# Node stage of a feed-forward layer: norms ahead of the activations, router dot products on VectorE, four parts between groups, the choice beside groups two and three

### What is the reference?

```python
# layer 2 of 4; x is (6250, 256) and comes out of a graph-attention layer,
# h + relu(h_s + aggregated messages)
def _L0_ffn_ref(x, attention_mask, wr, br, w1, b1, w2, b2):     # H = 1024
    weights = (jnp.einsum('bsd,do->bso', x, wr) + br)[..., 0]   # the router
    k = max(1, int(0.5 * s)); kk = k - 1
    _, idx = jax.lax.top_k(weights, k)
    sel_idx = idx[:, :kk]
    sel = jnp.take_along_axis(x, sel_idx[:, :, None], axis=1)
    h = jax.nn.gelu(jnp.einsum('bkd,dh->bkh', sel, w1) + b1)
    y = jnp.einsum('bkh,hd->bkd', h, w2) + b2
    y = y * jnp.take_along_axis(weights, sel_idx, axis=1)[..., None]
    processed = jnp.zeros_like(x).at[batch_idx, sel_idx].set(y)
    return processed + x
```

### What does the change do?

TensorE does four parts between groups instead of two (`SLOT`), so 36 instead of 18 before the choice. ScalarE writes the norms of group i in the middle of those parts and copies group i out of PSUM after them. The router's product leaves TensorE (two products with one column for each block): VectorE multiplies each row block by the weights and sums it, before the norm is applied, and the norm is applied to the 50 sums at the end. Four groups (`KNOWN`) instead of three have their outputs taken before the gates are known: groups 0 and 1 in the node phase, 2 and 3 beside the choice. The sort's merge phases lie beside groups 4 to 6 instead of 3 to 5. The search's counts lie beside groups 7 and 8 instead of 6 to 8, with 30 instead of 25 of the 50 on VectorE.

```diff
+VP = 6                       # of 10 counts, those of VectorE (before: PU // 2 = 5)
...
-    KNOWN = 3
+    KNOWN = 4
+    SLOT = 4
...
-    wr = s.sb("wr", [P, 2])
+    wr = s.sb("wr", [P, D])
...
             def add_nodes(i):
...
-                v.sem_inc(hs_read, 1)
...
+                for j in range(SUPER):
+                    n = i * SUPER + j
+                    ln.mark(v.tensor_tensor_reduce(hr[z][:, j, :], g.x[:, n, :], wr[:], 1.0, 0.0, ALU.mult, ALU.add,
+                                                   dots[:, n:n + 1]))
+                ln.settle()
+                v.sem_inc(hs_read, 1)
+            def weights():
+                ln.mark(v.tensor_reduce(wsum[:], wr[:], AX.X, ALU.add))
+                ln.link(v.tensor_tensor(dots[:], dots[:], g.rstd[:], ALU.mult))
+                ln.link(v.scalar_tensor_tensor(out=wgt[:], in0=shift[:], scalar=wsum[:], in1=dots[:], op0=ALU.mult, op1=ALU.add))
+                ln.link(v.tensor_scalar(wgt[:], wgt[:], br[:], None, ALU.add))
...
-            for i, places in ((6, (0,)), (7, (1, 2)), (8, (3, 4))):
...
+            for j in range(SUPER):
+                for _ in range(3):
+                    next(work)
+                finish_output(7, j)
+            lookup.place(v, ln, 0)
+            lookup.place(v, ln, 1)
+            for j in range(SUPER):
+                for _ in range(3):
+                    next(work)
+                finish_output(8, j)
+            for k in range(2, 5):
+                lookup.place(v, ln, k)
...
             def turn(i):
...
-                pe.wait_ge(copied, (i + 1) * SUPER)
-                for j in range(SUPER):
-                    b = i * SUPER + j
-                    for k in range(2):
-                        ins = pe.matmul(pw[:, b:b + 1], xnt[:, i, k, j * P:(j + 1) * P], wr[:, k:k + 1],
-                                        start=(k == 0), stop=(k == 1))
-                ins.then_inc(weighed, 1)
             def hide(i, c):
                 for z in range(2):
+                    if c == 0 and z == 0:
+                        pe.wait_ge(copied, (i + 1) * SUPER)
...
             for i in range(1, turns):
-                go(2)
+                go(SLOT)
                 turn(i)
...
+            # ScalarE: norm(i) and copies(i), before one function
             for i in range(1, turns):
+                go(SLOT // 2)
                 norm(i)
+                go(SLOT - SLOT // 2)
+                copies(i)
```

More of the change, by code:

```diff
@@ L469, in by_vector @@
     def by_vector(self, k):
-        return range(k * PU, k * PU + PU // 2)
+        return range(k * PU, k * PU + VP)
     def by_scalar(self, k):
-        return range(k * PU + PU // 2, (k + 1) * PU)
+        return range(k * PU + VP, (k + 1) * PU)
     def ids(self, v, ln):
@@ L513, in count @@
     def count(self, v, ln, b):
-        n = b // PU * (PU // 2) + b % PU
+        n = b // PU * VP + b % PU
         if n >= 2:
@@ L521, in sign @@
         act.wait_ge(self.held, 1)
-        n = k * (PU // 2) + b % (PU // 2)
+        n = k * (PU - VP) + b % PU - VP
         if n:
@@ L528, in place @@
     def place(self, v, ln, k):
-        now, signs = slice(k * PU, (k + 1) * PU), slice(k * PU + PU // 2, (k + 1) * PU)
-        v.wait_ge(self.signed, (k + 1) * (PU // 2))
+        now, signs = slice(k * PU, (k + 1) * PU), slice(k * PU + VP, (k + 1) * PU)
+        v.wait_ge(self.signed, (k + 1) * (PU - VP))
         ln.settle()
@@ L1335, in first_ffn @@
     mv = s.sb("mv", [P, 3, SUPER])
-    wr = s.sb("wr", [P, 2])
-    br = s.sb("br", [P, 1])
+    wr = s.sb("wr", [P, D])
+    br, wsum = s.sb("br", [P, 1]), s.sb("wsum", [P, 1])
+    dots = s.sb("dots", [P, NB])
     std, shift, twice, wgt, chosen, gates, mask, key, sure = (s.sb(n, [P, NB]) for n in (
@@ L1350, in first_ffn @@
     small = s.ps("small")
-    pw, pc = small[:, 0:NB], small[:, NB:NB + WAYS]
-    w_got, rows_read, hs_read, var_ready, std_ready, stats_ready, normed, turned, copied, weighed, doubled = (s.sem(x) for x in (
-        "w_got", "rows_read", "hs_read", "var_ready", "std_ready", "stats_ready", "normed", "turned", "copied", "weighed", "doubled"))
+    pc = small[:, 0:WAYS]
+    w_got, rows_read, hs_read, var_ready, std_ready, stats_ready, normed, turned, copied, doubled = (s.sem(x) for x in (
+        "w_got", "rows_read", "hs_read", "var_ready", "std_ready", "stats_ready", "normed", "turned", "copied", "doubled"))
     counted, summed, hidden, acted, out_ready, out_read, dve = (s.sem(x) for x in (
@@ L1366, in _ @@
         def _(sp):
-            with nc.allow_non_contiguous_dma("two weights for a lane"):
-                sp.dma_start(wr[:], g.ins["L0_ffn_wr"].rearrange("(k p) o -> p (k o)", p=P)).then_inc(w_got, 16)
+            sp.dma_start(wr[:], g.ins["L0_ffn_wr"].rearrange("n o -> (n o)").partition_broadcast(P)).then_inc(w_got, 16)
             sp.dma_start(br[:], g.ins["L0_ffn_br"].partition_broadcast(P)).then_inc(w_got, 16)
@@ L1426, in add_nodes @@
                                        op0=ALU.mult, op1=ALU.add).then_inc(var_ready, 1)
+                if i == 0:
+                    v.wait_ge(w_got, 32)
+                for j in range(SUPER):
[9 more added lines that the diff above has]
+                ln.link(v.tensor_scalar(wgt[:], wgt[:], br[:], None, ALU.add))
             def scales(i):
@@ L1460, in beside_choice @@
             def beside_choice():
+                for j in range(SUPER):
+                    output(2, j)
+                    yield
                 sort.take(0)
@@ L1463, in beside_choice @@
                 sort.stage(8)
-                yield
-                for j in range(SUPER):
-                    output(1, j)
-                    yield
                 sort.stage(4)
@@ L1474, in beside_choice @@
                 yield
-                yield
-                for j in range(3):
-                    output(2, j)
+                for j in range(SUPER):
+                    output(3, j)
                     yield
@@ L1526, in merge_phase @@
             def merge_phase(i):
-                j = i + 1
+                j = i - KNOWN + first + 1
                 lanes = list(range(phases[j] - sort.bits_j - 1, -1, -1))
-                sort.take(2 * (i - 2))
+                sort.take(2 * (i - KNOWN + 1))
                 for b in lanes[:2]:
@@ L1537, in merge_phase @@
                 finish_output(i, 2)
-                sort.take(2 * (i - 2) + 1)
+                sort.take(2 * (i - KNOWN + 1) + 1)
                 for b in range(sort.bits_j - 1, -1, -1):
@@ L1564, in _ @@
                     v.wait_ge(got, 64)
-                if i == 6:
+                if i == 4:
                     output(0, 0)
                     output(0, 1)
-                if i == 7:
+                if i == 5:
                     output(0, 2)
                     output(0, 3)
+                    output(0, 4)
+                if i == 7:
+                    output(1, 0)
+                    output(1, 1)
                 if i == 8:
-                    output(0, 4)
+                    output(1, 2)
+                    output(1, 3)
+                    output(1, 4)
             scales(turns - 1)
-            v.wait_ge(w_got, 32)
-            v.wait_ge(weighed, turns)
-            ln.link(v.tensor_scalar(wgt[:], pw, br[:], None, ALU.add))
+            weights()
             choose(beside_choice())
-            output(2, 3)
             sort.take(1)
-            output(2, 4)
             for b in range(sort.bits_j - 1, -1, -1):
@@ L1585, in _ @@
                 gate_output(n // SUPER, n % SUPER)
-            for i in range(KNOWN, 6):
+            for i in range(KNOWN, KNOWN + 3):
                 merge_phase(i)
-                next_phase(i + 2)
+                next_phase(i - KNOWN + first + 2)
             lookup.take_firsts(v, ln)
             work = counts()
-            for i, places in ((6, (0,)), (7, (1, 2)), (8, (3, 4))):
[L1592 to L1600, removed]
+            for j in range(SUPER):
+                for _ in range(3):
[3 more added lines that the diff above has]
+            lookup.place(v, ln, 1)
+            for j in range(SUPER):
+                for _ in range(3):
+                    next(work)
+                finish_output(8, j)
+            assert next(work, None) is None
+            for k in range(2, 5):
+                lookup.place(v, ln, k)
             for j in range(SUPER):
@@ L1674, in pick @@
                 pe.matmul(pc[:, 0:n], g.ones[:], cnt[:, 0:n], start=True, stop=True).then_inc(summed, 1)
-            pe.wait_ge(w_got, 32)
             turn(0)
@@ L1679, in _ @@
             for i in range(1, turns):
-                go(2)
+                go(SLOT)
                 turn(i)
+            pe.wait_ge(copied, NB)
             sort.transpose(pe, 0)
[L1683 to L1687, removed]
+            for m in range(5):
                 go(1)
                 pick(m)
-            for m in range(7, 10):
+            for m in range(5, 9):
                 go(2)
```

(45 more changed lines are left out.)

### What did one profiled run look like?

The page is one execution under the profiler, slowest core; times in us unless marked ns, Lnnn a source line. Parts: engine busy times, 40 slices in busy tenths (PEclk is TensorE's granted clock), DMA queues, the critical chain, the costliest instruction groups (busy, mean ns, idle before and its releaser), DMA issues. The chain is left out here.

```text
span 4970.0 us, 45446 instructions
## 1 busy us (share of the span) xinstructions
PE 2328.1 (47%) x8846; PEld 1733.1 (35%) x8846; DVE 2992.1 (60%) x9040; ACT 1820.7 (37%) x5848; POOL 3016.6 (61%) x3012
## 2 busy tenths in 40 slices
PE   0521121211279997555555554046666666666200
PEld 0311111111157773344444443035544444444100
DVE  8568878877534756688888888654222222222228
ACT  2144434343334241477777777012222222222000
POOL 4477777777410033677777776516777777777730
PEclk9955555555568998555555555566888888788555
DMA  2278888888538002566666665121112221221116
GB/s 94 70 284 307 308 298 310 307 301 310 189 130 342 9 27 91 177 223 223 221 215 225 219 213 178 47 66 34 41 40 41 45 40 40 40 41 41 30 51 220
DMA packets 248060, 756.80 MB, mean 152 GB/s; under 512 B 72498, under 2 KB 140140, under 8 KB 218156
## 3 DMA queue, kind: packets, MB, share of 16 engines
q1 hardware_dynamic: 111324, 501.39, 26.4%
q0 software_dynamic: 121776, 239.79, 18.0%
q10 hardware_dynamic: 14752, 13.51, 0.9%
HBM read 469.12 MB, written 285.37 MB: 152 GB/s over the span
## 5 line engine op out<-in xcount | busy, mean ns | idle before, releaser
L2340 POOL DMA_INDIRECT x1l_ge<-rtable,x1e_src x1024 | 981.6, 959 | 327.9 <-issue 311.4
L1973 POOL DMA_INDIRECT g1e_kv<-kvtable,g_src x782 | 823.9, 1054 | 242.9 <-issue 236.1
L1088 POOL DMA_INDIRECT g0e_zg<-ztable,g_src x782 | 792.7, 1014 | 243.5 <-issue 238.0
L2045 ACT ACTIVATE g1e_kv<-g1e_kv 128x32 f32<-128x32 f32 x3128 | 690.1, 315 | 0.0
L1999 PE MATMUL g1e_pe<-g_wedge,g1e_eat 64*128 64x128 f32 x1564 | 414.9, 439 | 446.1 <-DVE g1e_kv L2082 424.5
L1999 PEld LDWEIGHTS g1e_pe<-g_wedge,g1e_eat 64*128 64x128 f32 x1564 | 350.2, 324 | 530.4 <-issue 522.1
L2475 PE MATMUL x1l_ph<-x1l_xt,x1r_w 128*128 128x320 f32 x1280 | 382.8, 459 | 234.0 <-ACT x1l_ht L2519 233.4
L1197 PE MATMUL g0e_pt<-g0e_dg,g0e_xn 128*128 128x128 f32 x200 | 59.9, 454 | 755.6 <-ACT g0e_dg L1226 726.3
L1177 DVE SCALAR_TENSOR_TENSOR g0e_ob<-g0e_ob,g0e_wd,g0e_zg 128x256 f32<-128x256 f32 x782 | 381.8, 488 | 42.4 <-ACT g0e_zg L1257 15.9
L2475 PEld LDWEIGHTS x1l_ph<-x1l_xt,x1r_w 128*128 128x128 f32 x1280 | 257.5, 203 | 351.3 <-ACT x1l_ht L2519 243.6
L2485 PE MATMUL x1l_py<-x1r_w,x1l_ht 128*128 128x256 f32 x1600 | 367.1, 390 | 25.7 <-DVE x1l_yb L2391 25.7
(11 more groups left out here) (453 smaller groups left out, 5060.1 us busy)
## 6 DMA issues: line engine op xcount, KB each, us to landing
gat_sums<-g0e_ob SPq DMA_DIRECT2D x46, 2193.0 KB, 8.4
g0e_ea<-in_edge_attr SPq DMA_DIRECT2D x46, 2176.0 KB, 14.5
msg_sums<-g1e_ob SPq DMA_DIRECT2D x46, 1156.0 KB, 4.5
qfirst<-f_zero SPq DMA_DIRECT2D x46, 1088.0 KB, 27.4
g1e_qd<-qfirst SPq DMA_DIRECT2D x46, 1088.0 KB, 5.4
expert_outputs<-x1l_yb SPq DMA_DIRECT2D x40, 640.0 KB, 3.0
x1g_y<-expert_outputs SPq DMA_DIRECT2D x10, 2560.0 KB, 9.6
g1e_ea<-in_edge_attr SPq DMA_DIRECT2D x46, 544.0 KB, 6.8
```

Of the source, the lines that this page charges most:

```text
L1088: pool.indirect_dma_start(zg[h][:, k, :], None, ztable, bass.IndirectOffsetOnAxis(ap=g.src[:, col:col + 1], axis=0)).then_inc(z_got[h], 16)
L1973: pool.indirect_dma_start(kv[t % KV][:, k, 0:2 * MSG], None, kvtable, bass.IndirectOffsetOnAxis(ap=g.src[:, col:col + 1], axis=0)).then_in ...
L2045: ins = act.activation(vv, vv, ACT.Copy, scale=kv[t % KV][:, k, 2 * MSG + a:2 * MSG + a + 1])
L2340: pool.indirect_dma_start(ge[k][:, c, :], None, table, bass.IndirectOffsetOnAxis(ap=src[:, col:col + 1], axis=0)).then_inc(got[k], 16)
```

### How fast was the old version?

| what | value |
|---|---|
| median of 3 runs | 4981.67 us (4980.15 to 4983.91) |
| the profiled execution's own time | 4971.7 us |
| its span | 4970.0 us |
| granted TensorE clock, mean of the span | 0.662 |
| first norm of the stage, last product of the stage, last VectorE work of the stage | 1345 us, 1857 us, 1868 us |
| busy in the span: PE, DVE, ACT, POOL | 2328.1, 2992.1, 1820.7, 3016.6 us |

### What did the forecast say?

Prediction: ScalarE and TensorE alternate in the node phase, then TensorE is the limit and sets the stage's end. Terms -45, -20 and +6 were written as -57 us, giving 4925 us, between 4895 and 4952.

### Faster or slower?

Faster: a run takes 1.1% less time than it did.

The changed kernel takes 4928.38 us, median of 4 runs (4923.74 to 4932.16), beside 4982.79 us of the kernel before (4 runs, 4980.15 to 4984.2): ratio 0.9891, 95% interval 0.9874 to 0.9908, 54.4 us less. Forecast were 4925 us.

What follows compares the result with a forecast made beforehand.

Steps and rivals of the forecast that it cites:

- 13 hide and 5 down parts, about 45 us, leave the stretch in which TensorE is the limit: TensorE-bound stretch of some 321 us: 13 x 2.15 + 5 x 3.5, about 45 us, move into the node phase.
- the node phase goes from 190 to about 167 us: Node phase: about 18 us a group instead of 20, mixed clock near 0.75, so 167 us instead of 190.
- norms beside the products instead of before them help the node phase: Node phase: norms run beside products instead of before them; no size of its own, inside the -20 us.
- the tail gives 6 us back: Tail: 30 late gathers instead of 20, 37 us; stage ends about 17 us after the last product, not 11: +6.
- -45, -20 and +6: Forecast terms in us: -45 from the TensorE-bound stretch, -20 for the node phase, +6 for the tail.
- What would have made the kernel slower: Node phase at half clock, 26 us a group, late counts and gathers 20 us more: near 4995 us; slower 0.04.

### Why was the prediction right, and where its account was not?

The stage has four pieces here: the time up to its first norm; the node phase, in which ten groups of rows are normalised and transposed, with some parts of the feed-forward product between two groups; the stretch in which TensorE does the rest of the parts and is the limit; and the tail, from its last product to the next layer. A hide part is a piece of the first product with its GELU, a down part a piece of the second.

**The main cause of the 54 us is that the router's dot products left TensorE.** They stood in line with everything else in the node phase: 20 one-column instructions a group, 44.3 us in all. With the row sums on VectorE alone, and the rest of the kernel before untouched, the node phase went from 190.9 to 145.9 us and the kernel from 4979.9 to 4937.6 us, ratio 0.9914 (0.9898 to 0.9931). TensorE's busy time in the node phase fell by 44.7 us (137.7 to 93.0), its idle time stayed (53.2 and 52.9 us). VectorE takes the sums almost for nothing: about 0.50 us a block of 128 rows, in a node phase in which it is busy 87 us of 164. Everything else in the change together adds a difference of 10.3 us to that in the profiles (the next layer begins at 1818.4 instead of 1828.7 us). Of this rest, only the place of the norms and the release of the last gathers were changed by themselves; the four parts between groups, the fourth group of early outputs and the new places of the sort and the counts were measured only together.

Why one column cost so much: each of these instructions loads a 128 by 128 operand first, and the trace shows both busy alike, 43.4 us of operand loading beside 44.3 us of product. That the load sets the price is read from this; no run turned the two operands round. The Trainium skill, page "TensorE: Matmul & The Clock Gate", section "LDWEIGHTS (loading the stationary operand)", says that such a load goes by its columns, P / 1.2 ns, which for 128 columns gives an estimate of 107 ns. The trace comes near it at a granted clock of 1.00, where an instruction took 2.39/20 = 0.12 us; at 0.50, the clock of these products in the kernel before, it took 4.42/20 = 0.22 us, twice that figure, and there the measurement decides.

**Step: 13 hide and 5 down parts, about 45 us, leave the stretch in which TensorE is the limit.** Right in mechanism, a little large: 320.7 to 279.8 us, 40.9 us. TensorE's busy time there fell by 44.6 us (315.95 to 271.33); the rest was lost again in waits, as it stood idle 8.5 us there instead of 4.7 us. One down part alone waited 4.5 us for VectorE, which had sort stages and 20 gated sums in a row to finish first.

**Step: the node phase goes from 190 to about 167 us.** Measured 164.5. The forecast was composed of about 18 us a group at a clock of 0.75; the trace has 17.8 us a group on average, from 12.3 to 23.5 us, at a clock of 0.85. The result is the net of two effects that the prediction did not take apart. The row sums alone give -45.0 us. The 18 more parts, with the rest of the change, then cost 18.6 us (145.9 to 164.5), for about 45 us of work at full clock: TensorE's idle time falls by 14.8 us (52.9 to 38.1) and its busy time rises by 33.4 us only (93.0 to 126.4), as the granted clock is 0.85 instead of 0.72.

**Step: norms beside the products instead of before them help the node phase. This step failed.** With the norms of eight of the nine groups put back behind the four parts the kernel took 4930.4 us beside 4928.4 us, and the node phase 163.3 us beside 164.5. ScalarE's two table loads and five norms, some 6 us, keep TensorE waiting either way: 35.9 us of waits in the node phase with the norms ahead, for free PSUM buffers above all, and 36.7 us with them in line, above all for the normalised rows and their transposed copies. No number of the prediction hung on this step alone, which is why the total stood. Whether the order counts with two parts between the groups, no run shows.

**Step: the tail gives 6 us back.** Mis-sized: VectorE's last instruction begins 19.7 us after the last product instead of 11.3, so 8.4 us, and the next layer starts another 1.1 us later behind it, 9.5 us in all (16.3 to 25.8). The 30 late gathers are the cause: with those of two block groups released when their own counts are ready, the tail was 16.3 us again, and the 1.1 us were gone with them; by what way the gathers cause these stays open. The estimate let the gathers begin with TensorE's last group, 29 us before its end. They begin 24.5 us before it: TensorE takes 31.1 us for that group, but VectorE, with three counts of 1.2 us between outputs, is 5.6 us behind it with group 8, and prepares the gathers for another 1 us. They take 39.5 us where the estimate had 37.

**Not in the prediction:** the first norm comes 3.0 us later. VectorE does the row sums of group 0 before it passes on that group's scales: from its last work on the variance to the scales it needs 5.0 us instead of 2.9, so 2.1 us of the three. The rest lies in the gathered sums: VectorE starts on them 1.0 us later than in the kernel before. It does so 16.5 to 17.6 us after clearing the tile `f_zero` in all four profiles with row sums, and 15.4 us after it in both without; why is open.

**The sum.** The prediction added -45, -20 and +6 and wrote -57; exactly that is -59, and its own node phase of 167 us would have made the middle term -23. Measured in pieces it is -40.9 - 26.4 + 9.5 + 3.0 = -54.8 us (-54.7 before rounding), and -54.4 us by the medians. The two large terms were off by 4 and 6 us with opposite signs, the tail by 3.5, the first norm by 3.0 and the addition by 2: that they leave 3 us between them is luck.

As an account of what is worth what the prediction would have misled. It named the moved parts first and the router's products second, inside a net of -20. The runs show 42.4 us for the products by themselves and 22.8 us for all the rest by itself (4957.2 beside 4979.9 us). Taken last, on top of the other, the products are worth some 29 to 32 us and the rest 9 to 12 us, so the products are the larger part in either order. (The lower figures are differences of medians between the variants and the changed kernel, the higher ones go by each one's distance from the kernel before in its own set of runs.) The two add up to 65 us and give 54 together. The largest piece of that is in the node phase, where taking the products off gives 45.0 us with two parts between the groups and 38.7 us with four. In the fuller node phase the router's products ran wholly or partly at 2.4 GHz in most groups and took 30.2 us instead of 44.3 us, so there was less to win from them; with them TensorE was busy 41.8 us more in the node phase, not 30.2 us, at a granted clock of 0.80 instead of 0.85, so they went with slower work beside them too.

What would have made the kernel slower did not come: a group with its exchanges in line at the half clock, 26 us. The granted clock was 0.85, not 0.5.

### What carries over to other kernels?

A product with one column cost about as much as its whole operand load; where the row it needs already lies in VectorE's hands and VectorE is half idle, a row sum there can be almost free. Price every term at the clock of its own stretch, and do not add gains that come from the same stretch: the second can be worth less once the first is taken. Moving an instruction of ScalarE ahead of others did not help here, where three PSUM buffers were too few to bridge its length; look which wait it makes, not only which it ends.

### What did the runs show of the hardware?

The same ten products took 4.42 us at a granted clock of 0.50 and 2.39 us at 1.00, a ratio of 1.85, so these small instructions with their loads gain nearly the whole of the doubled clock.

In the changed kernel a table load of ScalarE takes 1.28 us and the next function starts 0.02 us after it (1377.35 + 1.28, then 1378.65). The Trainium skill, page "ScalarE: Activation LUTs", section "What ACT_TABLE_LOAD costs", gives the same 1283 ns and adds some 1380 ns of draining, 2.66 us for a switch; here no gap of that size stands before or behind the load (the GELU before it ends at 1377.34), and the measurement decides.
